# Joining the row maxima of two halves over one operand, ahead of the normalization, and copying a head pair's high values in two slots

**Trace summary.** One profiled execution on the slowest core, in us unless ns is written; L12 is line 12 of the kernel. 1 busy time (PEld: TensorE's weight loads), 2 busy tenths in 40 slices (PEclk: granted clock), 3 DMA queues, 4 the chain that ended last, 5 costly groups with the idle time before them and its releaser, 6 DMA issues. The chain is left out here.

```text
span 1093.1 us, 23916 instructions
## 1 busy us (share of the span) xinstructions
PE 835.0 (76%) x8914; PEld 601.1 (55%) x8915; DVE 650.3 (59%) x1111; ACT 531.7 (49%) x1142; POOL 577.5 (53%) x540
## 2 busy tenths in 40 slices
PE   1367687898889889988998898630049999999980
PEld 1133555566656666666666565530027777777760
DVE  5556585786777677766766754767414444444434
ACT  2115565666666666666655677583313332333220
POOL 6115574876887688668766868475811111111110
PEclk9668898999999999999999999655569999999995
DMA  4323224733312231233223212146611111111106
GB/s 163 97 72 102 74 67 123 198 87 79 98 54 65 78 97 50 69 79 89 59 65 83 72 33 102 40 157 243 220 49 38 38 47 40 38 40 46 39 25 230
DMA packets 71730, 94.24 MB, mean 86 GB/s; under 512 B 6784, under 2 KB 61312, under 8 KB 71392
## 3 DMA queue, kind: packets, MB, share of 16 engines
q1 hardware_dynamic: 65360, 79.57, 24.9%
q0 software_dynamic: 4176, 11.43, 3.0%
q10 hardware_dynamic: 2112, 2.10, 0.6%
HBM read 59.67 MB, written 33.33 MB: 85 GB/s over the span
## 5 line engine op out<-in xcount | busy, mean ns | idle before, releaser
L376 POOL TENSOR_TENSOR probs<-p,probs 128x512 f16<-128x512 f32 (+3 forms) x384 | 375.8, 999 | 170.8 <-ACT probs L426 169.4
L425 ACT ACTIVATE p<-st 128x512 f32<-128x512 f32 (+3 forms) x384 | 192.6, 502 | 202.4 <-PE st L559 125.3
L690 DVE TENSOR_REDUCE mx<-pair 128x2 f32<-128x1024 f32 (+1 forms) x192 | 183.2, 956 | 124.5 <-PE pair L537 101.5
L426 ACT ACTIVATE probs<-st 128x512 f16<-128x512 f32 (+3 forms) x384 | 193.8, 505 | 0.0
L1130 POOL DMA_INDIRECT choice_y<-y_sb,store_index x39 | 37.4, 958 | 229.5 <-DVE y_sb L1206 229.5
L554 PE MATMUL st<-stack 128*128 128x512 f16 (+3 forms) x384 | 128.3, 334 | 34.1 <-ACT probs L426 32.0
L574 PEld LDWEIGHTS ctx<-v,probs 128*128 128x128 f16 x3456 | 124.2, 99 | 20.6 <-issue 4.3
L574 PE MATMUL ctx<-v,probs 128*128 128x65 f16 x3456 | 134.1, 195 | 1.8 <-DVE v L684 0.7
L534 PE MATMUL pair<-stack 128*128 128x512 f16 (+3 forms) x384 | 105.1, 338 | 37.8 <-DMA stack<-qk_rows 12.2
L556 PE MATMUL st<-aug 65*128 65x512 f16 (+3 forms) x384 | 128.7, 335 | 0.0
L1160 ACT ACTIVATE hT<-bank 128x512 f16<-128x512 f32 x78 | 34.0, 488 | 139.5 <-PE bank L1263 139.5
(11 more groups left out here) (143 smaller groups left out, 1401.6 us busy)
## 6 DMA issues: line engine op xcount, KB each, us to landing
qk_rows<-high SPq DMA_DIRECT2D x32, 256.0 KB, 2.5
qk_rows<-low SPq DMA_DIRECT2D x32, 256.0 KB, 2.5
stack<-qk_rows SPq DMA_DIRECT2D x32, 256.0 KB, 3.5
stack<-qk_rows SPq DMA_DIRECT2D x64, 128.0 KB, 3.4
aug<-qk_rows SPq DMA_DIRECT2D x32, 256.0 KB, 4.3
w_in<-gate SPq DMA_DIRECT2D x8, 704.0 KB, 5.2
w_in<-up SPq DMA_DIRECT2D x8, 704.0 KB, 5.0
w_in<-down SPq DMA_DIRECT2D x8, 640.0 KB, 5.9
```

What stands on the lines that cost most here:

```text
L376: nc.gpsimd.tensor_tensor(p16[1][:, s // NPC, c:c + w], p32[:, s % RING, 0:w], p16[0][:, s // NPC, c:c + w], ALU.subtract).then_inc(plo_do ...
L425: nc.scalar.activation(p32[:, s % RING, 0:w], st_ps[s % 2][:, 0:w], ACT.Exp)
L426: nc.scalar.activation(p16[0][:, s // NPC, c:c + w], st_ps[s % 2][:, 0:w], ACT.Exp).then_inc(st_free, 1)
L690: nc.vector.reduce_max(mx[:, hf, :].rearrange("p (h q) -> p h q", h=2)[:, :, qt], pair_ps[PAIR["max", n, i] % 2][:, :, 0:w], AX.X).then_in ...
```

**Timings so far.**

| | before |
|---|---|
| time, median of 3 runs | 1098.86 us (1094.17 to 1102.01) |
| time of the profiled execution | 1095.19 us |
| its span | 1093.1 us |
| busy: TensorE (PE), its weight loads (PEld) | 835.0 us (76%), 601.1 us (55%) |
| busy: VectorE (DVE), ScalarE (ACT), GpSimd (POOL) | 650.3 us (59%), 531.7 us (49%), 577.5 us (53%) |
| 340 to 480 us, in the attention: PE, DVE, ACT, POOL busy | 124.2, 99.7, 90.1, 108.3 of 140 us; granted clock 1.00 |

**Computes.**

```python
B, S, HID, H, D = 2, 1024, 256, 16, 64
qkv = einsum('bsh,hf->bsf', layernorm(h), wqkv).reshape(b, s, 3, H, D)
q, k, v = qkv[:, :, 0], qkv[:, :, 1], qkv[:, :, 2]
q, k = rope_alternate(q, pos), rope_alternate(k, pos)
logits = einsum('bqhd,bkhd->bhqk', q / sqrt(D), k)
probs = softmax(logits + causal, axis=-1)
ctx = einsum('bhqk,bkhd->bqhd', probs, v).reshape(b, s, H * D)
h = h + einsum('bsf,fh->bsh', ctx, wo)
h = h + moe(layernorm(h))
```

**Patch.** The maxima tile `mx` gets the two halves as its innermost dimension. The step that joins them was a multiplication of both halves by -1/64 and then a minimum of the two products; it is now a maximum over the innermost dimension and then a multiplication of the joined 16 columns. In the slot where both lie, this step now stands before the normalization on VectorE, and no longer behind it. The copy of the high values, one instruction of 1024 columns at slot -4, becomes two of 512 columns at slots -4 and -3, and the low values move from slot -3 to slot -2. (Slots repeat every 24: slot -7 is slot 17 of the unit ahead, where it normalizes (0, 1), and slot -2 is its slot 22, where it normalizes (1, 0).)

```diff
-V_AT, VHIGH_AT, VLOW_AT = -5, -4, -3
+V_AT, VHIGH_AT, VLOW_AT = -5, (-4, -3), -2
...
-        mx = sb("mx", [P, 2, 16], F32)
-        mneg = sb("mneg", [P, 2, 16], F32)
+        mx = sb("mx", [P, 16, 2], F32)
+        mrow = sb("mrow", [P, 16], F32)
...
-            def value_high(n):
+            def value_high(n, f):
                 act.wait_ge(v_ready, n + 1)
-                source = pair_ps[PAIR["v", n, 0] % 2][:, :, :].rearrange("p f (t h d) -> p (f t) h d", t=4, h=2)
-                nc.scalar.activation(v[:, 0, n % 2, :, :, 0:D], source, ACT.Copy).then_inc(vhi_ready, 1)
+                source = pair_ps[PAIR["v", n, 0] % 2][:, f, :].rearrange("p (t h d) -> p t h d", t=4, h=2)
+                nc.scalar.activation(v[:, 0, n % 2, 4 * f:4 * f + 4, :, 0:D], source, ACT.Copy).then_inc(vhi_ready, 1)
...
             def value_low(n):
-                dve.wait_ge(vhi_ready, n + 1)
+                dve.wait_ge(vhi_ready, 2 * n + 2)
...
-                nc.vector.reduce_max(mx[:, hf, :].rearrange("p (h q) -> p h q", h=2)[:, :, qt],
+                nc.vector.reduce_max(mx[:, :, hf].rearrange("p (h q) -> p h q", h=2)[:, :, qt],
                                      pair_ps[PAIR["max", n, i] % 2][:, :, 0:w], AX.X).then_inc(max_done, 1)
...
             def negate(n):
                 dve.wait_ge(max_done, NMP * (n + 1))
-                nc.vector.tensor_scalar(mneg[:], mx[:], -1.0 / M_SCALE, None, ALU.mult).then_inc(mneg_ready, 1)
+                nc.vector.reduce_max(mrow[:], mx[:], AX.X).then_inc(mneg_ready, 1)
                 dve.wait_ge(mneg_ready, n + 1)
-                nc.vector.tensor_tensor(m16[:], mneg[:, 0, :], mneg[:, 1, :], ALU.min).then_inc(m16_ready, 1)
+                nc.vector.tensor_scalar(m16[:], mrow[:], -1.0 / M_SCALE, None, ALU.mult).then_inc(m16_ready, 1)
...
                 if unit_at(g, VLOW_AT) is not None:
                     value_low(unit_at(g, VLOW_AT))
+                if unit_at(g, NEGATE_AT) is not None:
+                    negate(unit_at(g, NEGATE_AT))
                 for n, (hh, half) in events(g, NORMAL_AT):
                     normalize(n, hh, half)
-                if unit_at(g, NEGATE_AT) is not None:
-                    negate(unit_at(g, NEGATE_AT))
```

More of the change, by code:

```diff
@@ L459, in _ @@
                     maxima(unit_at(g, ROWS_AT))
-                if unit_at(g, VHIGH_AT) is not None:
-                    value_high(unit_at(g, VHIGH_AT))
+                for f in range(2):
+                    if unit_at(g, VHIGH_AT[f]) is not None:
+                        value_high(unit_at(g, VHIGH_AT[f]), f)
                 if g - 1 in X_AT:
@@ L629, in _ @@
             nc.vector.memset(v[:, 1, :, :, :, D:D + 1], 0.0).then_inc(s_setup, 1)
-            nc.vector.memset(mx[:, 1, :], -3.0e38).then_inc(s_setup, 1)
+            nc.vector.memset(mx[:, :, 1], -3.0e38).then_inc(s_setup, 1)
             dve.wait_ge(s_setup, 4)
```

**Forecast.** TensorE was taken to set the attention's pace; 1.4 us less 1.0 us left some 0.4 to 0.5 us in each of 16 units, about 7 us, so 1091.5 us was predicted, with a range of 1079 to 1101 us.

**Effect.** New time over old: 1.0087, so slower.

| | before | after |
|---|---|---|
| time, median of 8 runs each | 1095.38 us (1093.19 to 1102.01) | 1105.82 us (1104.11 to 1107.18) |
| ratio after to before | | 1.0087, 95% interval 1.0064 to 1.0109 |
| span of the profiled execution | 1093.1 us | 1103.9 us |
| last product with the values starts | 686.2 us | 696.3 us |
| one unit in the steady part | 36.83 us | 37.41 us |

The change makes the kernel slower by 0.9%. The whole loss lies in the attention: its last product with the values starts 10.1 us later, and what follows takes about as long as before (1093.1 - 686.2 = 406.9 us against 1103.9 - 696.3 = 407.6 us).

A forecast was written before the change was run, and what follows sets the result against it.

The forecast's parts named there:

- the joined row's head start: In each attention unit, one-operand join steps ready the row sooner; transposition and value projection come about 1.4 us earlier.
- the longer chain of the values: Copy, low values, next maxima tile: the second half copy follows another slot's exponentials, adding about 1.0 us a unit.
- TensorE no longer waits for ScalarE on the way: Between transposition and next maxima tile, TensorE has no ScalarE wait, arriving early and waiting there; no size given.
- The slower case that was named: Maximum over two columns held up 1 us like the join: 0.55 us gained against 1.0 us lost, about 1106 us.
- The extra instruction: On ScalarE, the second instruction from splitting the copy of the high values adds perhaps 0.05 us to the chain.

**Why the prediction was wrong.**

The forecast was 1091.5 us, about 7 us faster than before; the kernel took 1105.82 us, 10.4 us slower. A unit is one of the 16 pieces into which the attention is cut, 24 slots of about 1.5 us each. Its values are split into a high half, which ScalarE copies, and a low half, which VectorE makes as a difference once the high half is there.

**The main cause.** The change is slower because splitting the copy of the high values puts a whole slot's exponentials between its two halves, and TensorE waits for the low values that need both. The wait ahead of the next maxima tile, which reuses the values' PSUM tile, grew from 0.15 to 1.41 us in a unit. With the copy split and the old join kept, a unit takes 37.66 us against 36.83 us before; with both half copies one behind the other in the same slot, the low values back in theirs, and all else of the change kept, it takes 36.65 us, and the kernel 1091.98 us against 1105.82 us.

**What failed: that the joined row's head start reaches the value projection.** The prediction said that the transposition of the joined row, *and the value projection behind it*, come about 1.4 us earlier. The row did come earlier: the transposition's wait fell from 1.53 to 0.42 us, 1.1 us. But between the transposition and the projection, TensorE's order has the scores of slot 19, and these need a bank that the exponentials of slot 17 free. In the profile of before these ended at 433.22, 0.15 us ahead of the old transposition's start at 433.37. The earlier row therefore turned most of its wait into a wait of 0.80 us for ScalarE. With the new join and the old single copy a unit is 0.25 us shorter, not 1.4 us, and the kernel takes 1089.48 us. That ScalarE is the second wait is shown by the pair of runs that move its copy of the rotated high half behind the exponentials of slot 17: nothing is gained with the old join (a unit of 36.83 us), and 0.68 us in a unit with the new one (35.90 us).

**What held: the longer chain of the values.** The chain from the exponentials of slot 20 over the copy and the low values to the next maxima tile was forecast to grow by about 1.0 us in a unit. It grew by 0.82 us (3.33 to 4.15 us), and with the copy split and the old join kept a unit is 0.83 us longer. The forecast priced the exponentials that come between at slot 20's 0.97 us; those of slot 21, which do come between, are on 384 columns and took 0.74 us (445.04 to 445.78). It also said that TensorE no longer waits for ScalarE on the way; the wait ahead of slot 23's scores fell only from 1.06 to 0.63 us. So the sum was to be 1.4 less 1.0, a gain of 0.4 us; it was 0.25 less 0.83, a loss of 0.58 us, and 16 units of it are 9.3 us of the 10.4 us between the medians.

**The slower case that was named did not happen as told.** It was that the maximum over two columns is held for 1 us like the old join, with 1106 us. The time came out almost there, but the maximum takes 0.19 us. The multiplication behind it takes 0.44 us, not 0.24 us; the two steps together take 0.63 us where about 0.48 us was put, which is half of the 0.3 us that the row came later than forecast. That the time agrees with this case is a coincidence.

**The extra instruction.** It was put at 0.05 us. The half copies take a median of 0.606 us and the whole one, before, 1.034 us, so the split itself adds 0.18 us of ScalarE's work; with both in one slot they overlap, take 1.10 us (0.11 us less than twice 0.606), and a unit is only 0.07 us longer than with one copy. From the two sizes a copy costs (1.034 - 0.606) / 512 = 0.84 ns for a column and about 0.18 us besides. The Trainium skill, "ScalarE: Activation LUTs", section "What ACT_TABLE_LOAD costs", gives 0.833 ns and 186 ns for an instruction with immediate scale and bias, and an overlap of about 93 ns between neighbours; these traces agree, with 0.84 ns, 0.18 us and 0.11 us.

**What to carry to other kernels.**

A wait that ends last hides the one that ends just before it: before pricing its removal, walk from the waiting instruction to the next one of the same engine and ask when *its* inputs were there. Here that second wait ended 0.15 us ahead of the first, and could be read from the profile of before. And when an instruction is cut in two to let other work in between, whoever needs both halves waits for that other work too; cut it only where nothing near the end of the path reads the whole.

**What the runs showed of the hardware.**

**A join of 16 columns took as long as the GpSimd instructions that ran beside it.** The old join, of two operands from SBUF, took 0.18 us in the first unit, when GpSimd was idle, and a median of 1.07 us in all units; in one unit in the middle of the attention it ran beside a row of six GpSimd instructions that took 6.59 us, 1.1 us each. As a maximum over one operand it takes 0.17 to 0.19 us throughout. The Trainium skill, "SBUF — State Buffer", section "SBUF: two separate sides", says that a VectorE instruction with two SBUF inputs and a GpSimd instruction that reads SBUF share a pair of ports, which the one that comes first holds to its end; the two durations fit this, and no run here tests it by itself. VectorE's low half of the rotated operand, a difference of two SBUF operands, took 1.70 us behind the earlier join in one unit of the changed kernel, and 1.21 us in the same unit of before; no wait of TensorE between 200 and 660 us names it.

**TensorE's granted clock fell behind waits of 1.4 to 1.5 us, in one kernel again and again.** That kernel has the copy split and the old join kept. In its slowest profile, the view of stretches (busy us of PE, PEld, DVE, ACT, POOL, granted clock, share and rate of the DMA) shows, and the change in the same stretches shows behind it:

```profile
340.00:480.00 140.00, 124.71 (x1447) 87.48 (x1445) 92.48 (x116) 81.57 (x189) 95.07 (x89) 0.93 0.21 59
480.00:620.00 140.00, 123.40 (x1482) 88.01 (x1480) 88.45 (x111) 82.11 (x189) 98.59 (x92) 0.91 0.24 69
```

```profile
340.00:480.00 140.00, 124.32 (x1581) 86.21 (x1578) 100.70 (x126) 88.14 (x206) 106.08 (x99) 1.00 0.24 67
480.00:620.00 140.00, 123.55 (x1575) 85.89 (x1573) 97.64 (x124) 86.87 (x204) 102.39 (x97) 1.00 0.25 70
```

The two kernels differ only in the join and its place. The granted clock, 1.00 at full speed (2.4 GHz), was 0.93 and 0.91 in the stretches of the one, so parts of them ran at the lower level of 1.2 GHz, and 1.00 in the other. In the first profile the clock fell twice in most units: behind the wait of 1.53 us for the joined row, where the 48 products of the value projection then took 4.47 us instead of 2.84 us, and again behind the wait of 1.41 us for the low values. A unit of this kernel takes 37.66 us without a fall, 39.29 us with one and 40.91 us with two, so one fall costs 1.6 us. Single falls stand in other traces as well: between 200 and 640 us there is one in that of before, behind a wait of 1.53 us for the row (a unit of 38.46 us instead of 36.83 us), one in that of the change, behind a wait of 1.41 us for the low values, and three with the old join and the copy of the rotated high half moved. None stands there in the three traces with the new join and without another slot's exponentials between the copies, which keep neither of these two waits.

With the split copy and the old join, six of eight executions took 1117 to 1134 us at a granted clock of 0.879 to 0.894 over the run; the other two, at 0.898, took 1107.61 and 1108.63 us. Most waits of this length have no fall behind them. That the two waits together bring the clock down so often is what these runs suggest; no run tests it, and it stays open.
